# A fourth small table looked up exactly instead of in two parts

### What is the reference?

```python
e = jnp.stack([tbl_0[ids[:, 0]], ..., tbl_26[ids[:, 26]]], axis=1)      # 2048 x 27 x 128
interactions = jnp.einsum('bfd,bgd->bfg', e, e).reshape(B, F * F)
z = jnp.concatenate([r_bottom_mlp_out, interactions[:, TRIL_IDX]], axis=1)
h = jnp.concatenate([z, r_bottom_mlp_out], axis=1)                      # 607 columns
h = jnp.maximum(h @ W_top1 + b_top1, 0.0)
h = jnp.maximum(h @ W_top2 + b_top2, 0.0)
y = h @ W_top3
```

### Which lines change?

Table 3 joins the exactly looked up tables: it has no high and low part, is multiplied as fp32, and frees its stage buffer when its lookup ends. The slots for parts are dealt to nine tables. VectorE makes seven masks of the third group ahead of its first low part, which is table 4's. The waits of the gathers and TensorE's order of one lookup and one transpose follow.

```diff
-DIRECT = (0, 1, 2)
+DIRECT = (0, 1, 2, 3)
 SPLIT = [k for k in range(HOT) if k not in DIRECT]
...
-MASKS_AND_LOWS = [("masks", 0, range(8)), ("masks", 1, range(8)), ("masks", 2, range(5)), ("low", 3),
-        ("masks", 2, range(5, 10)), ("low", 4), ("masks", 3, range(2)), ("low", 5), ("masks", 3, range(2, 7)), ("low", 6),
-        ("masks", 3, range(7, 10)), ("masks", 4, range(1)), ("low", 7), ("masks", 4, range(1, 2)), ("low", 8),
-        ("masks", 4, range(2, 5)), ("low", 9), ("masks", 4, range(5, 8)),
+MASKS_AND_LOWS = [("masks", 0, range(8)), ("masks", 1, range(8)), ("masks", 2, range(7)), ("low", 4),
+        ("masks", 2, range(7, 10)), ("low", 5), ("masks", 3, range(2)), ("low", 6), ("masks", 3, range(2, 7)), ("low", 7),
+        ("masks", 3, range(7, 10)), ("masks", 4, range(1)), ("low", 8), ("masks", 4, range(1, 4)), ("low", 9),
+        ("masks", 4, range(4, 8)),
         ("low", 10), ("low", 11), ("low", 12)]
 
-HIGHS_BEFORE = {1: (3,), 2: (4, 5), 3: (6,), 4: (7,), 5: (8,), 7: (9, 10, 11), 9: (12,)}
-
-
-GATHER_AFTER = {6: ("mask", 1, 7), 7: ("mask", 2, 1), 8: ("low", 3), 9: ("mask", 2, 5), 10: ("mask", 2, 7),
-        11: ("low", 4), 12: ("low", 5), 13: ("mask", 3, 4), 14: ("low", 6), 15: ("mask", 3, 8),
-        16: ("low", 7), 17: ("low", 8), 18: ("mask", 4, 3), 19: ("low", 9), 20: ("mask", 4, 6),
-        21: ("mask", 4, 7), 22: ("low", 10), 23: ("low", 11), 24: ("lookup", 10), 25: ("lookup", 11), 26: ("lookup", 11),
+HIGHS_BEFORE = {2: (4,), 3: (5,), 4: (6,), 5: (7,), 6: (8,), 7: (9,), 8: (10, 11), 9: (12,)}
+
+
+GATHER_AFTER = {6: ("mask", 1, 7), 7: ("mask", 2, 1), 8: ("mask", 2, 5), 9: ("low", 4), 10: ("mask", 2, 8),
+        11: ("low", 5), 12: ("low", 6), 13: ("mask", 3, 4), 14: ("low", 7), 15: ("mask", 3, 9),
+        16: ("low", 8), 17: ("mask", 4, 2), 18: ("low", 9), 19: ("mask", 4, 5), 20: ("mask", 4, 6),
+        21: ("low", 10), 22: ("low", 11), 23: ("low", 12), 24: ("lookup", 10), 25: ("lookup", 11), 26: ("lookup", 11),
         27: ("lookup", 12)}
...
-        ("lookup", 2), ("lookup", 3), ("lookup", 4), ("lookup", 5), ("lookup", 6), ("transpose", 0, 0), ("lookup", 7), ("lookup", 8), ("transpose", 0, 1), ("transpose", 0, 2),
+        ("lookup", 2), ("lookup", 3), ("lookup", 4), ("lookup", 5), ("lookup", 6), ("transpose", 0, 0), ("lookup", 7), ("transpose", 0, 1), ("lookup", 8), ("transpose", 0, 2),
```

### Where does the old version spend its time?

One profiled execution on the slowest core, in us unless ns is written; L12 is line 12 of the kernel. 1 busy time (PEld: TensorE's weight loads), 2 busy tenths in 40 slices (PEclk: granted clock), 3 DMA queues, 4 the chain that ended last, 5 costly groups with the idle time before them and its releaser, 6 DMA issues.

```text
span 73.5 us, 1606 instructions; the slowest of 8 cores (70.0 to 73.5 us)
## 1 busy us (share of the span) xinstructions
PE 63.9 (87%) x637; PEld 59.6 (81%) x637; DVE 45.5 (62%) x83; ACT 37.8 (51%) x64; POOL 40.7 (55%) x58
## 2 busy tenths in 40 slices
PE   4999999999289979799989999968279999999980
PEld 4998888889189777799969998848079999979950
DVE  3589999697999989999999000308915430311210
ACT  2498030744892839966993367608935430323111
POOL 2389999638755768657679899980085016000000
PEclk9999999999999999999999999999995699999999
DMA  0879999999999999969993499211013003100000
GB/s 4 100 205 234 270 283 349 288 318 330 279 234 300 301 276 359 292 127 260 271 295 95 99 322 210 60 45 36 0 42 71 3 0 88 32 0 0 0 0 0
DMA packets 5577, 11.90 MB, mean 162 GB/s; under 512 B 1683, under 2 KB 2660, under 8 KB 5569
## 3 DMA queue, kind: packets, MB, share of 16 engines
q1 hardware_dynamic: 4317, 9.73, 46.9%
q0 software_dynamic: 1152, 1.98, 10.5%
q10 hardware_dynamic: 100, 0.08, 0.5%
HBM read 11.40 MB, written 0.00 MB: 155 GB/s over the span
## 4 chain that ended last, share of the span: by engine, by line
PE 70%; DMA 10%; ACT 10%; issue 4%; another core or an unknown queue 3%; DVE 0%
PE col_bank L624 15%; PE col_bank L621 11%; PE mlp_bank L621 10%; DMA stage<-in_hot_tables 10%; PE gram_bank L645 9%; ACT eT L457 5%; PE col_bank L670 5%; PE mlp_bank L658 5%; ACT pairs L467 4%; PE gram_bank L658 3%; PE col_bank L694 3%; PE gram_bank L596 2%; PE mlp_bank L652 2%; PE col_bank L681 2%
## 5 line engine op out<-in xcount | busy, mean ns | idle before, releaser
L371 POOL DMA_INDIRECT rows<-in_tbl,idx x28 | 31.1, 1111 | 12.1 <-DVE parts L536 7.5
L529 DVE TENSOR_SCALAR mask<-pairs,rowid 128x512 fp32r<-128x512 f32 (+2 forms) x44 | 22.4, 566 | 1.2 <-issue 0.8
L452 ACT ACTIVATE parts<-stage 128x1024 fp32r<-128x1024 f32 (+1 forms) x10 | 11.6, 1171 | 8.7 <-DMA stage<-in_hot_tables 8.1
L621 PE MATMUL mlp_bank<-mask,parts 128*128 128x256 f32 x92 | 12.1, 288 | 2.7 <-DVE parts L536 1.6
L621 PEld LDWEIGHTS mlp_bank<-mask,parts 128*128 128x128 f32 x92 | 11.3, 191 | 3.4 <-DVE parts L536 1.8
L536 DVE TENSOR_TENSOR parts<-stage,parts 128x1024 fp32r<-128x1024 f32 (+1 forms) x10 | 13.3, 1349 | 0.5 <-issue 0.5
L645 PE MATMUL gram_bank<-eT 128*58 128x52 f32 x256 | 9.8, 241 | 3.0 <-ACT eT L457 2.0
L457 ACT ACTIVATE eT<-col_bank 128x256 f32<-128x256 f32 (+1 forms) x14 | 9.5, 727 | 5.5 <-PE col_bank L624 3.1
L645 PEld LDWEIGHTS gram_bank<-eT 128*58 128x58 f32 x256 | 9.1, 157 | 4.0 <-ACT eT L457 2.2
L621 PE MATMUL col_bank<-mask,parts 128*128 128x256 f32 x88 | 11.6, 286 | 0.7 <-ACT eT L457 0.7
L621 PEld LDWEIGHTS col_bank<-mask,parts 128*128 128x128 f32 x88 | 10.9, 191 | 0.9 <-ACT eT L457 0.9
(11 more groups left out here) (48 smaller groups left out, 55.3 us busy)
## 6 DMA issues: line engine op xcount, KB each, us to landing
stage<-in_hot_tables SPq DMA_DIRECT2D x7, 512.0 KB
stage<-in_hot_tables SPq DMA_DIRECT2D x5, 640.0 KB
stage<-in_hot_tables SPq DMA_DIRECT2D x2, 256.0 KB
w<-in_w_pairs SPq DMA_DIRECT2D x2, 256.0 KB
stage<-in_w SPq DMA_DIRECT2D x1, 512.0 KB
rows<-in_tbl,idx POOLq DMA_INDIRECT x28
w<-in_w_bottom_a SPq DMA_DIRECT2D x1, 256.0 KB
stage<-in_w_bottom_b SPq DMA_DIRECT2D x1, 256.0 KB
```

The costliest lines, as they stand in the source:

```text
L371: pool.indirect_dma_start(out=rows_of(h, f), out_offset=None, in_=tables[GATHERED_TABLES[f]], in_offset=bass.IndirectOffsetOnAxis(ap=idx[: ...
L452: nc.scalar.activation(part_of(k, 0), stage_of(k), ACT.Copy).then_inc(high_made, 1)
L529: nc.vector.tensor_scalar(mask_of(n, c), ids_of(ks), row_of(ks[0], c), None, ALU.is_equal).then_inc(masks_made[n], 1)
L621: last = nc.tensor.matmul(out, part_of(k, part)[:, c * D:(c + 1) * D], one_hot, start=(c == 0 and part == 0), stop=(last_chunk and part == ...
```

### How long did it take before?

| | us |
|---|---|
| median of 3 runs (lowest to highest) | 75.85 (75.68 to 75.94) |
| the profiled execution's own time | 75.27 |
| its span on the slowest core (spans of the cores) | 73.5 (70.0 to 73.5) |
| TensorE matmul busy | 63.9 (87%) |
| VectorE busy | 45.5 (62%) |
| ScalarE busy | 37.8 (51%) |
| GpSimd busy | 40.7 (55%) |

### What was predicted before the run?

VectorE was taken to set the pace between 14 and 38 us. Its balance, 2.1 + 0.1 - 0.51 - 0.49 - 1.14 = about +0.1 us, on 75.85 gave 75.95 us; predicted 75.9 us, range 75.1 to 76.7 us.

### What happened to the run time?

Change in run time: +1.7%.

The changed kernel takes 77.1 us (median; 76.38 to 80.14), the kernel before 75.85 us in the same sittings: a ratio of 1.0167, with a 95% interval of 1.0126 to 1.0209. That is slower by about 1.27 us, above the range of the forecast.

A forecast was written before the change was run, and what follows sets the result against it.

The forecast's parts named there:

- VectorE sets the pace up to the lookup of table 10: Between 14 and 38 us VectorE makes masks and low parts almost without a gap; TensorE's lookups start as low parts end.
- The longer exact lookup hides in a wait that TensorE had, and table 4's lookup starts at the old moment: On TensorE, lookup 3 runs from 16.9 to about 20.5 us, filling a 1.64 us idle time that ended at 20.48.
- VectorE idles 2.1 us for table 4: VectorE finishes its masks at 15.1 us and idles some 2.1 us until table 4's high part ends at 17.27 us.
- VectorE's balance is +0.1 us: When low part 10 begins: 2.1 + 0.1 idle now, minus 0.51 and 0.49 idle before, minus 1.14 for the removed low part.
- the wait of the one mask that waits for a gather: VectorE's second idle time, 0.49 us before, should shrink to about 0.1 us.
- What follows is unchanged.: After TensorE's wait for low part 10, which ends at about the old time, nothing more is added.
- The way to slower that it named, a late table 8,: Table 8's load lands 3.6 us later, holding VectorE up some 1.8 us: 77.7 us; slower by over 0.3% overall had 0.31.

### Why was the prediction wrong?

The forecast was 75.9 us, between 75.1 and 76.7 us, no change to speak of; measured were 77.1 us, 1.0167 times the time before. The main cause is that the last of the 28 gathers goes out 1.82 us later (50.10 against 48.28 us, mean of the cores), and TensorE waits for its rows before the last transposes and pair products. The larger part of it, 1.26 us, comes from the gathers' gates, the steps that they wait for: table 9's low part (what VectorE subtracts for a table in two parts) now releases gather 18 instead of 19, so one more gather stands in GpSimd's unbroken chain. With only those gates put back in the changed kernel the ratio to the old one fell to 1.0018 (0.9967 to 1.0070); with only those gates moved in the old kernel the last gather came 12.73 instead of 11.38 us after table 10's low part and the time was 77.22 us (76.78 to 77.58, three runs) against a single run of 76.09 us.

- **VectorE sets the pace up to the lookup of table 10.** Right where it counts: that lookup started behind its low part in both kernels, and on all cores the first pair products shifted by the same amount as the low part, within 0.02 us.
- **The longer exact lookup hides in a wait that TensorE had, and table 4's lookup starts at the old moment.** Right in what it costs: it took 3.62 us, and with half of its chunks left out the changed kernel took 77.59 and 77.89 us against 76.09 us for the old one, no faster. The moment was wrong: on all cores table 4's lookup follows the exact lookup without a wait, at 19.75 us instead of 20.41 us in the mean, while its low part had ended at 18.64 us.
- **VectorE idles 2.1 us for table 4.** Right in size: 1.99 us in the mean of the cores.
- **VectorE's balance is +0.1 us.** Probably mis-sized: table 10's low part came 0.56 us later in one profile of each kernel. Certain is the wait of the one mask that waits for a gather: put at 0.1 us, it stayed 0.43 us on every core, since that gather now itself waits for table 4's low part. On two cores VectorE waited another 0.24 and 0.54 us for table 6's high part. The rest can be scatter: in the old kernel with only the gates moved, the low part came 0.52 us later than in the old kernel's own profile. With the idle time filled by masks as well as the gates put back, the low part came 0.68 us earlier than with the gates alone, and the ratio was 0.9985 (0.9939 to 1.0031), an interval that overlaps the one above; what VectorE's delay costs in time is not shown.
- **"What follows is unchanged."** After table 10's low part, the forecast added nothing to the time. This is the step that failed. What follows hangs on two things, the lookups and the gathers, and the diff changed which event releases all but two of gathers 8 to 23. The forecast named them in no term of its sum, and they put 1.26 us on the last gather.
- **The way to slower that it named, a late table 8,** did not happen: on the slowest core of each profile its high part started at 27.31 against 27.02 us, and VectorE waited for it on no core.

Why one more gather cost this much: on core 7 the last gather went out 2.18 us later, 0.71 us with table 10's low part and 1.47 us behind it. The gather in flight when VectorE's last low part ended went on for 0.83 us more in both kernels, and behind it five gathers were left in the old kernel and six in the changed one, 1.55 us apart. Two of the gathers in the chain now took 1.52 and 2.01 us, while VectorE made the last three low parts. The Trainium skill ("GPSIMD Engine Reference", section 8, Key points) says that GpSimd shares its SBUF interfaces with VectorE and contends with VectorE instructions of two SBUF inputs. The trace agrees in part: a low part has two inputs, and once they were done each gather took 0.95 us; but in the old kernel one gather on core 7 took only 0.94 us (from 37.64 us) while low parts ran, and the next 1.68 us.

### What carries over to other kernels?

When a step is taken out of a list by which other engines count their progress, lay the old and new gates side by side and ask, for each engine, how many items still follow the last gate that really holds it up. GpSimd idled 14.2 us ahead of its gathers here and still ended in a chain with no slack: look at what an engine's last item releases. A forecast that ends with "the rest is unchanged" has to name every engine that feeds the rest.

### What did the runs show of the hardware?

On some cores TensorE's clock fell in the last pair products. In the changed kernel on core 7, after TensorE had idled 0.70 and 1.53 us between transposes, the windows of one microsecond show this (window, length, TensorE busy, granted clock, DMA share, GB/s):

```profile
53.00:54.00 1.00, 0.37 (x14) 1.00 0.36 77
54.00:55.00 1.00, 1.00 (x34) 0.67 0.09 19
55.00:56.00 1.00, 1.00 (x26) 0.50 0.07 16
56.00:57.00 1.00, 1.00 (x26) 0.50 0.00 0
```

At 0.50, the 1.2 GHz level, the four pair sets took 5.21 us, against 3.62 us on the five cores that did not have it. Three of the eight cores had it in the profile of each of the two kernels, so it is no likely cause of the difference between them.

On cores 0 to 3, in both kernels, TensorE issued the first pair sets in short bursts with gaps of 0.2 to 0.5 us that no wait in the profile explains. The gaps ended some 0.5 us after the last gather: in the changed kernel on core 1 the last burst starts at 51.94 us, and the last gather ran from 50.56 to 51.51 us; in the old kernel on core 3 the two figures were 49.55 and 49.08 us. TensorE on core 1, changed kernel:

```profile
51.19 0.36 PE L645 MATMUL gram_bank<-eT 128*58 128x52 f32 x5 [0.35 <-issue]
51.94 2.67 PE L645 MATMUL gram_bank<-eT 128*58 128x52 f32 x49 [0.39 <-issue]
```

Cores 4 to 7 showed no such gaps in either profile. What the gaps are was not tried; their timing suggests that the end hangs on the last gather on those cores too, and no experiment shows it.
